# Gated attention over 16 batches: x's statistics summed by ScalarE, and the last batch's attention split between two engines

### What does this kernel compute?

```python
xn = _ln(x, ln_w, ln_b)                      # mean and variance of each row of 512
q = softmax(reshape(xn @ Wq + bq, (b, t, h, dh)), axis=-1)
k = softmax(reshape(xn @ Wk + bk + (1 - mask) * -1e6, (b, t, h, dh)), axis=1)
v = reshape((xn @ Wv + bv) * mask, (b, t, h, dh))
att = einsum('bnhd,bnhl->bhdl', k, v)
y = reshape(einsum('bnhd,bhdl->bnhl', q, att), (b, t, d))
scale, shift = split(silu(cond) @ W_emb + b_emb, 2)
hh = _ln(y, ln2_w, ln2_b) * (1 + scale) + shift
out = x + silu(hh) @ W_out + b_out
```

### What was edited?

For batches from the third on, the mean and the variance of x are no longer taken by VectorE (bn_stats and bn_aggr), but by ScalarE, in two passes over each tile that sum along the row with an accumulator: a scaled copy for the mean, and the square of x less the mean for the variance. They stand ahead of the normalisation of that batch, and GpSimd's small operations on them stand after its residual add. In the second batch, ScalarE's and GpSimd's lists are ordered anew, and W_out's scaling moves from ScalarE to GpSimd. In the last batch, the high part of attention is computed straight from its sum, and the copies to the other half of the partitions go to ScalarE; q's sums and reciprocals are taken tile by tile between the y tiles; three of four modulations are ScalarE's, and one VectorE's. ScalarE's v_high goes before h_high there. Declarations of tiles and semaphores are left out below.

```diff
@@ -14,6 +14,8 @@
 X_SCALE = 2.0 ** 10
...
+X_ROOT = 1 / (X_SCALE * math.sqrt(512))
 EXP_SHIFT = 12 * math.log(2.0)
...
@@ -382,28 +389,43 @@
             nc.gpsimd.memset(minus_scale[:], -X_SCALE).then_inc(const_ready, 1)
+            nc.gpsimd.memset(x_eps[:], EPS * X_SCALE ** -2).then_inc(const_ready, 1)
+            nc.gpsimd.memset(x_unroot[:], 1 / X_ROOT).then_inc(const_ready, 1)
             pool.wait_ge(ident_clear, 1)
...
-            def rstd_of_x(n):
...
-                pool.wait_ge(xhat_ready, NT * n)
-                pool.wait_ge(xmv_ready, NT * (n + 1))
+            def rstd_of_x1():
...
+                pool.wait_ge(xhat_ready, NT)
+                pool.wait_ge(xmv_ready, NT * 2)
                 nc.gpsimd.tensor_tensor(x_var[:], x_mv[:, :, 1], eps[:], ALU.add).then_inc(xvar_ready, 1)
                 nc.gpsimd.tensor_tensor(x_neg[:], x_mv[:, :, 0], minus_scale[:], ALU.mult).then_inc(xneg_ready, 1)
+                pool.wait_ge(xvar_ready, 1)
+                nc.gpsimd.tensor_tensor(x_root[:], x_var[:], half_power[:], ALU.pow).then_inc(xroot_ready, 1)
+                pool.wait_ge(xroot_ready, 1)
+                nc.gpsimd.tensor_tensor(x_rstd[:], x_root[:], x_scale[:], ALU.mult).then_inc(xrstd_ready, 1)
+                pool.wait_ge(xneg_ready, 1)
+                nc.gpsimd.tensor_tensor(x_off[:], x_root[:], x_neg[:], ALU.mult).then_inc(xrstd_ready, 1)
...
+            def rstd_of_x(n):
...
+                pool.wait_ge(xhat_ready, NT * n)
+                pool.wait_ge(xmean_ready, NT * (n - 1))
+                nc.gpsimd.tensor_tensor(x_neg[:], x_mean[:], x_unroot[:], ALU.mult).then_inc(xneg_ready, 1)
+                pool.wait_ge(xsquare_ready, NT * (n - 1))
+                nc.gpsimd.tensor_tensor(x_var[:], x_square[:], x_eps[:], ALU.add).then_inc(xvar_ready, 1)
                 pool.wait_ge(xvar_ready, n)
-                nc.gpsimd.tensor_tensor(x_root[:], x_var[:], half_power[:], ALU.pow).then_inc(xroot_ready, 1)
-                pool.wait_ge(xroot_ready, n)
-                nc.gpsimd.tensor_tensor(x_rstd[:], x_root[:], x_scale[:], ALU.mult).then_inc(xrstd_ready, 1)
+                nc.gpsimd.tensor_tensor(x_rstd[:], x_var[:], half_power[:], ALU.pow).then_inc(xrstd_ready, 1)
                 pool.wait_ge(xneg_ready, n)
-                nc.gpsimd.tensor_tensor(x_off[:], x_root[:], x_neg[:], ALU.mult).then_inc(xrstd_ready, 1)
+                pool.wait_ge(xrstd_ready, 2 * n + 3)
+                nc.gpsimd.tensor_tensor(x_off[:], x_rstd[:], x_neg[:], ALU.mult).then_inc(xrstd_ready, 1)
             def rstd_of_x0(pair):
                 lanes = slice(2 * pair, 2 * pair + 2)
-                pool.wait_ge(const_ready, 4)
+                pool.wait_ge(const_ready, 6)
                 pool.wait_ge(x0var_ready, 2 * pair + 2)
@@ -470,24 +492,26 @@
                 k_low(0, 1)
-                rstd_of_x(1)
+                rstd_of_x1()
                 k_low(0, 2)
...
                 for t in range(NT):
...
                 for t in range(NT):
                     q_low(0, t)
-                weight_low("o", wo_raw, wo_hi, wo_lo, wolo_ready)
+                pool.wait_ge(wscale_ready, 4)
+                for f in range(NF):
+                    nc.gpsimd.tensor_tensor(wo_raw[:, f, :], wo_raw[:, f, :], w_scale["o"].to_broadcast([P, D]),
+                                            ALU.mult).then_inc(wscaled_ready, 1)
+                rstd_of_x(2)
                 k_low(1, 0)
                 k_low(1, 1)
-                rstd_of_x(2)
                 k_low(1, 2)
...
                 for t in range(NT):
                     x_low(2, t)
-                pool.wait_ge(bias_loaded, 16 * 3)
-                residual(0)
+                weight_low("o", wo_raw, wo_hi, wo_lo, wolo_ready)
             def body(i):
                 if i > 1:
@@ -501,10 +525,13 @@
                 for t in range(NT):
                     q_low(i, t)
-                    if t == (NT - 1 if i == 1 else 0) and i + 2 < B:
-                        rstd_of_x(i + 2)
+                    if i == 1:
+                        pool.wait_ge(bias_loaded, 16 * 3)
+                        residual(0, (t,))
                 if i < B - 1:
                     residual(i)
+                if i + 2 < B:
+                    rstd_of_x(i + 2)
                 if i == B - 2:
@@ -512,10 +539,13 @@
             for i in range(1, B):
                 body(i)
-            for t in range(NT):
-                last_rstd(t)
-            for t in range(NT - 1):
-                last_h_low(t)
+            last_rstd(0)
+            last_rstd(1)
+            last_rstd(2)
+            last_h_low(0)
+            last_rstd(3)
+            last_h_low(1)
+            last_h_low(2)
...
         def _(act):
@@ -535,9 +565,6 @@
                 if m == "q":
                     act.wait_ge(part_done["q"], 1)
-                elif m == "o":
-                    for f in range(NF):
-                        act.wait_ge(whi_ready, 3 * NF + f + 1)
                 for f in blocks:
@@ -552,6 +579,21 @@
                     for n in range(NT):
...
                 nc.scalar.activation(x_split[:, t, HI], xhat[:, t, :], ACT.Copy).then_inc(xhi_ready, 1)
...
+            def x_sums(n):
...
+                act.wait_ge(x_loaded[n % NX], 16 * ((n + NX - 1) // NX))
+                for t in range(NT):
+                    if n < 4:
+                        act.wait_ge(xplo_ready, NT * (n - 2) + t + 1)
+                    else:
+                        act.wait_ge(xlo_ready, xlo_count(n - 1, t))
+                    nc.scalar.activation(xhat[:, t, :], xin[:, n % NX, t, :], ACT.Copy, scale=-X_ROOT / D,
+                                         accum_out=x_mean[:, t:t + 1]).then_inc(xmean_ready, 1)
+                for t in range(NT):
+                    act.wait_ge(xmean_ready, NT * (n - 2) + t + 1)
+                    nc.scalar.activation(xhat[:, t, :], xin[:, n % NX, t, :], ACT.Square, scale=X_ROOT, bias=x_mean[:, t:t + 1],
+                                         accum_out=x_square[:, t:t + 1]).then_inc(xsquare_ready, 1)
             def x_normalise(n, t):
                 if n == 0:
@@ -562,12 +604,8 @@
                     if n >= 2:
                         act.wait_ge(x_turned, x_turned_count(n - 1))
-                if n < 2:
-                    pass
-                elif n < 4:
-                    act.wait_ge(xplo_ready, NT * (n - 2) + t + 1)
-                else:
-                    act.wait_ge(xlo_ready, xlo_count(n - 1, t))
+                if n >= 2:
+                    act.wait_ge(xsquare_ready, NT * (n - 2) + t + 1)
                 nc.scalar.activation(xhat[:, t, :], xin[:, n % NX, t, :], ACT.Identity, scale=x_rstd[:, t:t + 1],
@@ -668,6 +706,14 @@
+            def last_att_across():
...
+                act.wait_ge(att_ready, B)
+                for e in range(2):
+                    lanes, others = slice(e * DH, (e + 1) * DH), slice((1 - e) * DH, (2 - e) * DH)
+                    nc.scalar.activation(att_twice[others, HI, :, e, :], att[lanes, :, :], ACT.Copy).then_inc(attcross_ready, 1)
+                att_low_across(B - 1)
...
             def att_low_across(i):
                 for e in range(2):
@@ -705,16 +751,27 @@
                 att_low_across(0)
-                weight_hi("o", wo_raw, wo_hi)
-                weight_scaled("o", wo_raw, wo_raw)
-                k_parts(1)
-                for t in range(NT):
-                    x_split_high(2, t)
+                x_sums(2)
+                k_exp(1, 0)
+                k_exp(1, 1)
+                k_high(1, 0)
+                k_exp(1, 2)
+                k_high(1, 1)
+                k_exp(1, 3)
+                k_high(1, 2)
+                k_high(1, 3)
+                for f in range(NF):
+                    act.wait_ge(wscaled_ready, NF * 3 + f + 1)
+                    nc.scalar.activation(wo_hi[:, f, :], wo_raw[:, f, :], ACT.Copy).then_inc(whi_ready, 1)
+                x_split_high(2, 0)
+                x_split_high(2, 1)
+                v_high(1, 0)
+                x_split_high(2, 2)
+                v_high(1, 1)
+                x_split_high(2, 3)
             def body(i):
                 if i == 1:
-                    v_high(1, 0)
-                    v_high(1, 1)
                     half_tanh(0, 0)
@@ -737,15 +794,22 @@
                     for t in range(NT):
-                        h_high(i - 1, t)
-                        v_high(i, t)
-                for t in range(NT):
+                        if i < B - 1:
+                            h_high(i - 1, t)
+                            v_high(i, t)
+                        else:
+                            v_high(i, t)
+                            h_high(i - 1, t)
+                for t in range(NT):
+                    if i == B - 1 and t == 3:
+                        last_att_across()
                     q_exp_high(i, t)
                 if i + 1 < B:
...
                 if i + 2 < B:
+                    x_sums(i + 2)
```

(121 more changed lines are left out.)

### What does the profiler show before the change?

The page is one execution under the profiler, slowest core; times in us unless marked ns, Lnnn a source line. Parts: engine busy times, 40 slices in busy tenths (PEclk is TensorE's granted clock), DMA queues, the critical chain, the costliest instruction groups (busy, mean ns, idle before and its releaser), DMA issues.

```text
span 798.7 us, 14806 instructions
## 1 busy us (share of the span) xinstructions
PE 755.4 (95%) x5279; PEld 371.1 (46%) x5279; DVE 734.7 (92%) x1397; ACT 523.6 (66%) x1241; POOL 409.5 (51%) x408
## 2 busy tenths in 40 slices
PE   6997889899999999999999999999999999999977
PEld 3453344344544444454444445444444544444443
DVE  6899999899998999999999999999999999999897
ACT  5788574775847567585756758575675857574644
POOL 1664954554635446463545646354564635457532
PEclk9999999999999999999999999999999999999999
DMA  9884675867577775756767685676858567474542
GB/s 312 299 173 111 130 128 156 151 160 146 130 156 152 172 153 148 161 118 174 147 171 154 146 162 123 172 147 167 156 149 158 124 172 147 113 158 107 93 66 106
DMA packets 288195, 121.21 MB, mean 152 GB/s; under 512 B 263581, under 2 KB 264297, under 8 KB 288121
## 3 DMA queue, kind: packets, MB, share of 16 engines
q1 hardware_dynamic: 287984, 120.17, 66.5%
q10 hardware_dynamic: 136, 0.10, 0.0%
HBM read 38.38 MB, written 16.84 MB: 69 GB/s over the span
## 4 chain that ended last, share of the span: by engine, by line
DVE 59%; ACT 28%; issue 6%; PE 5%; DMA 2%; POOL 0%; DVEq 0%; ACTq 0%; SPq 0%; POOLq 0%
ACT q L651 15%; DVE v_split L979 6%; DVE yhat L994 5%; DVE kT L961 5%; DVE y_stats L1069 5%; ACT kq_split L655 5%; DVE yhat L1064 5%; DVE att_twice L1051 4%; DVE yhat L987 4%; DVE xh_split L814 3%; DVE xin L1059 3%; DVE v L974 3%; DVE x_stats L799 3%; DVE h L999 3%; ACT h L619 2%
## 5 line engine op out<-in xcount | busy, mean ns | idle before, releaser
L1305 PE MATMUL bank<-wq_hi,xT 128*128 128x512 f16 x512 | 157.1, 382 | 5.2 <-DVE v L974 5.1
L1305 PE MATMUL bank<-wo_hi,hT 128*128 128x512 f16 x512 | 156.1, 380 | 4.4 <-DMA hT<-xh_split 2.6
L1305 PE MATMUL bank<-wv_hi,xT 128*128 128x512 f16 x504 | 153.8, 382 | 3.5 <-DVE yhat L1064 3.5
L448 POOL TENSOR_TENSOR kq_split<-kT,kq_split 128x512 f16<-128x512 f32 x64 | 80.8, 1269 | 129.2 <-ACT kq_split L638 129.1
L1305 PE MATMUL bank<-xT,wk_hi 128*128 128x512 f16 x480 | 142.8, 379 | 0.0
L651 ACT ACTIVATE q<-q,q_bias 128x64 f32<-128x64 f32 x512 | 128.6, 334 | 16.5 <-DVE q_bias L1009 16.4
L631 ACT ACTIVATE kT<-kT,k_bias 128x512 f32<-128x512 f32 x64 | 45.7, 715 | 132.1 <-DVE k_bias L970 132.1
L452 POOL TENSOR_TENSOR kq_split<-q,kq_split 128x512 f16<-128x512 f32 x64 | 74.3, 1160 | 100.2 <-ACT kq_split L655 100.2
L444 POOL TENSOR_TENSOR xh_split<-h,xh_split 128x512 f16<-128x512 f32 x60 | 75.4, 1268 | 49.5 <-ACT xh_split L626 49.5
L1305 PE MATMUL bank<-wq_lo,xT 128*128 128x512 f16 x256 | 97.6, 381 | 0.0
L1305 PE MATMUL bank<-wo_lo,hT 128*128 128x512 f16 x256 | 97.3, 380 | 0.0
(11 more groups left out here) (203 smaller groups left out, 1376.0 us busy)
## 6 DMA issues: line engine op xcount, KB each, us to landing
xin<-in_x SPq DMA_DIRECT2D x15, 1024.0 KB, 5.3
out<-xin SPq DMA_DIRECT2D x15, 1024.0 KB, 5.0
mod_all<-mod_rows_scratch SPq DMA_DIRECT2D x15, 512.0 KB, 4.4
mask_raw<-in_mask_BxSx_fk SPq DMA_DIRECT2D x16, 256.0 KB, 5.6
xin<-in_L_cond_W_emb SPq DMA_DIRECT2D x2, 1024.0 KB, 14.6
xin<-in_x SPq DMA_DIRECT2D x4, 256.0 KB, 3.8
h<-in_L_cond_Wk SPq DMA_DIRECT2D x4, 256.0 KB, 5.7
q<-in_L_cond_Wv SPq DMA_DIRECT2D x1, 1024.0 KB, 8.6
```

The lines of the kernel that those rows point to most:

```text
L448: nc.gpsimd.tensor_tensor(k_split[:, f, LO], kT[:, f, :], k_split[:, f, HI], ALU.subtract).then_inc(klo_ready, 1)
L1305: last = nc.tensor.matmul(dst, left, right, start=(n == 0), stop=(n == len(pairs) - 1))
```

### How fast was the old version?

| | before |
|---|---|
| median of 3 runs | 800.88 us (800.86 to 801.61) |
| profiled execution | 800.67 us, span 798.7 us |
| TensorE (PE) busy | 755.4 us, 95% |
| VectorE (DVE) busy | 734.7 us, 92% |
| ScalarE (ACT) busy | 523.6 us, 66% |
| GpSimd (POOL) busy | 409.5 us, 51% |
| mean granted TensorE clock | 0.994 of full speed |

### What did the forecast say?

The prediction took TensorE as the bound, though not quite all the time, with VectorE 92% busy behind it. 800.9 us less 10, 2.5 and 1 gave 787.4, taken as 788.5 for small new waits; range 783 to 796.

### What happened to the run time?

Faster: a run takes 2.7% less time than it did.

The changed kernel takes 779.50 us (median of 4 runs, 778.88 to 779.58) against 800.99 us before: 21.5 us less, a ratio of 0.9729 (0.9712 to 0.9745). The prediction said 788.5 us, with 783 as its lower bound.

What follows compares the result with a forecast made beforehand.

Steps and rivals of the forecast that it cites:

- ScalarE's new passes fit into its wait for k's bias: Steady batches: eight passes (6.1 us) and GpSimd's operations (1.5 us) nearly fit into ScalarE's 8.9 us wait per batch.
- The rival: Steady batches: ScalarE's 7.6 us overrun its first wait, VectorE stalls, 0.5 us lost in each of 13: 807 us; slower 0.08.
- The relief: Steady batches: x's statistics leaving VectorE, four of 681 ns and four of 158 ns, about 3.3 us a batch.
- the second batch's term: Second batch: about 1 us less, from the 2.6 us wait for hT.
- the steady batches': Steady batches: most of TensorE's 9.2 us waits for attention's low part and 2.4 us for v come back, say 10 us.
- what was held back: Whole kernel: small new waits give some gain back, so 788.5 us was taken instead of 787.4.
- the last batch's term: Last batch: of TensorE's 4.8 us wait for attention's copies, about 2.5 us less, by moving a q sum and overlapping copies.

### Why was the prediction right in its direction and wrong in its size?

**Main cause of the outcome.** VectorE paced the steady batches before, TensorE does after. With x's statistics off VectorE, the distance from one attention product to the next falls from 46.53 to 45.32 us, and TensorE is busy for all of the 45.32. That is 13.0 us from the third batch's attention product to the last one's; another 7.4 us fall in the two batches ahead of it. With the four bn_stats and four bn_aggr a batch put back on VectorE, unused, the kernel took 787.0 us instead of 779.5 and the distance was 46.02; with two bn_stats put back, 777.8 us and 45.32. So VectorE's load is worth 0.70 us of the 1.21, and about half of the relief gave the same distance. The other 0.51 us is an overlap with GpSimd that the change happened to undo (below).

**Right: whose work to take away, and the direction; half right: what bounds.** The prediction called TensorE the bound, with VectorE close behind it. The chain that ended last was VectorE's for 59% and TensorE's for 5%. But the prediction also said that TensorE's idle time ends on VectorE, that ScalarE's new passes fit into its wait for k's bias (8.9 us a batch), and that the time falls. ScalarE's eight passes take 5.4 us in the trace (4 of 0.61 and 4 of 0.71), under the estimated 6.1, and its wait for k's bias fell from 115.4 to 18.6 us. The kernel before with these passes added and their results unused took 801.5 us against 801.3: the new work is free. The rival, ScalarE late and VectorE stalled on v's high part, did not happen: that wait is 15.7 us in 13 batches, 17.0 before. The relief was taken as 3.3 us a batch, counting four bn_aggr at 158 ns each; four in a row take 0.38 us, so it is 3.1.

The sum came to 12.4 us less (13.5, and 1.1 held back) where 21.5 were measured. Of the 9 us missed, 6.4 are the second batch's term, 3.0 the steady batches' and 1.1 what was held back; the last batch's term was 1.7 too large.

**Wrong: the size of the steady gain, 10 us where it was 13.** The step took it from TensorE's idle time ahead of y, 0.77 us a batch, and ahead of v. The distance between products shows 1.21. A pipelined matmul is shown as busy for 0.38 us while the next one starts 0.22 us after it, so a stop hides part of its cost in the busy time of the last matmul before it. In the changed kernel a batch with a shown wait of 0.72 us is 0.87 longer than its neighbours. And before, a second wait, 0.2 us in most batches, stood ahead of the attention product, which the prediction left out:

```profile
PE bank L1481 <- issue: 3.6, 12, 0.8
```

Thirteen times 1.21 would be 15.7 us; 13.0 were measured, mainly because three distances in the changed kernel are above 45.32 us (by 2.4 in all). Start-to-start distances of a repeated stage give the loss; the waits give its cause.

**Missed whole: contention between VectorE and GpSimd.** 0.5 of the 1.21 us is not the statistics' work, as it stayed away when that work was put back. Before, VectorE's low part of x took 1.34 us in every batch, since GpSimd's low part of k, started 0.4 us ahead, lay over it; alone it takes 0.68. In the changed kernel it takes 0.69: VectorE reaches it 1.1 us earlier in the batch, and GpSimd's instruction starts 0.8 us behind it. With the statistics back on VectorE, unused, ScalarE's sums and GpSimd's operations on them, one behind the other, make ScalarE 1.0 us later, and GpSimd's instruction again misses it. Delaying ScalarE with eleven unused passes and nothing else made the kernel before 2.1 us faster (799.3 against 801.4), with that instruction at 0.69 us. It was 0.24 us a batch and not 0.5, since GpSimd's instruction now lay over a small one of VectorE's, which took 0.42 us longer; 0.66 less 0.42 is 0.24. The same contention is why VectorE's busy time fell by 1.2 us for 3.1 us of work taken off: in the changed kernel GpSimd lies over its silus, which take 4.7 us a batch instead of 2.7. With two bn_stats put back they take 3.6, and VectorE's busy time is the same 42.47 us. The rows of the changed kernel, VectorE's first:

```profile
454.61 1.31 DVE L1064 SCALAR_TENSOR_TENSOR h<-h,yhat 128x512 f32<-128x512 f32 x1
455.84 0.74 DVE L1039 SCALAR_TENSOR_TENSOR v<-bank,scal,bv_all 128x512 f32<-128x512 f32 x1
456.50 1.25 DVE L1064 SCALAR_TENSOR_TENSOR h<-h,yhat 128x512 f32<-128x512 f32 x1
...
454.21 1.16 POOL L470 TENSOR_TENSOR kq_split<-kT,kq_split 128x512 f16<-128x512 f32 x1 [1.66 <-ACT kq_split L676]
```

The silu's inputs both lie in SBUF, and it takes 1.3 us. The v row between, with one input from a bank, takes its usual 0.74. The Trainium skill says so on the page "SBUF — State Buffer", section "Who interferes with whom": "A DVE instruction with two SBUF inputs contends with a GpSimd instruction that reads SBUF". The trace agrees, and 1.31 less the 0.68 that a silu takes alone (0.63) is about the time that GpSimd's instruction still ran (0.76). It also fits that the second instruction to start is the longer one: where VectorE started first, GpSimd's low part of k took 1.53 us instead of 1.16.

**Wrong: the second batch, 1 us where it was 7.4.** The prediction took only the 2.6 us wait for hT. In the stretch from the first to the third attention product TensorE also waited 5.1 us for v and 3.5 for y's first tile, and VectorE had the statistics of three batches in it. After, the waits for v and hT are gone, 2.6 us for y's first tile are left, and a wait of 2.8 for attention is new. With the second batch alone put back into its old order, the third batch's statistics on VectorE included, the third product started 4.3 us later. The other 2.9 us stayed; they probably go with the two batches' statistics that ScalarE kept, but no run took those alone. That kernel took 780.7 us, only 1.2 over the changed one, for two reasons. The changed kernel later has three batches above the floor (45.97, 46.25, 46.19 us) and the other has one. And in the last batch TensorE's clock fell in the changed kernel and not in the other, which makes its last stretch 1.4 us shorter. What sets the three batches was not tried.

**Wrong: the last batch, 2.5 us where it was 0.8.** The wait for attention did fall, from 4.8 to 2.9 us, near what was said. The step that failed is that the end would come earlier by as much. From the first y matmul to the end the last batch is 1.2 us longer than before (29.8 against 28.6). Two turns wait for normalised tiles (0.80 and 0.57 us, none before), and only part of that is made up at hT (0.80 us of waits against 1.77). The clock is the smaller part: it fell behind the wait in both kernels, and the first turn comes 8.3 us after the first y matmul against 7.9. VectorE's list behind the first y tile was ordered anew, with q's sums and reciprocals among the tiles; which piece makes the tiles late was not separated. With the last batch alone put back as before, the stretch behind the last attention product was 0.65 us longer. The kernel took 1.7 us more, but the rest of that is TensorE's clock near the third batch, which fell to 0.62 for 4.5 us in that kernel and not in the changed one.

### What carries over to other kernels?

When two engines are both over 90% busy, busy time does not say which of them paces. Before, TensorE was busy for 45.55 us of a batch of 46.53 and VectorE for 43.65, and yet the chain ran on VectorE. Measure the distance between repeats of a stage, and put half and all of the work back: taking work off the pacing engine pays only until the other's floor (45.32 us here), and here about half of the relief would have done. An instruction of VectorE with two SBUF inputs whose duration is 1.3 us in one place of the batch and 0.7 in others is a sign of GpSimd beside it. Here a shift of GpSimd's start alone was worth 0.24 us a batch. And work taken off VectorE can bring an instruction with two such inputs under GpSimd's, so part of the relief is lost. Idle time of a third engine is the place to move work to, but its new lateness moves the engines behind it, for better or worse.

### What was not expected of the hardware?

GpSimd beside it makes even a VectorE instruction of two elements a lane slow: with eleven unused passes on ScalarE, k's maximum (128x2) started 0.59 us into GpSimd's low part of k, took 0.58 us instead of 0.16, and ended with it.

TensorE's clock after a stop of about the same length was not the same. The first 4.5 us from the first y matmul of the last batch, in the changed kernel (behind a wait of 2.87 us), and with half of VectorE's statistics put back (behind one of 2.96 us, from the same instructions):

```profile
747.90:752.40 4.50, 4.46 (x41) 2.26 (x42) 3.93 (x10) 2.62 (x9) 1.67 (x2) 0.62 0.22 42
```

```profile
746.50:751.00 4.50, 4.47 (x63) 2.85 (x64) 3.93 (x10) 2.60 (x9) 1.68 (x2) 1.00 0.22 42
```

The first was granted 0.62 of full speed on average, part of it at the lower of the two levels of 1.2 and 2.4 GHz, and issued 41 matmuls; the second kept 1.00 and issued 63. From the first y matmul to the first turn that is 8.3 us against 6.6, and to the end of the span 29.8 against 28.9. The length of the stop does not sort the cases: in the same place the clock also fell behind 4.81 us (the kernel before) and 4.31 us (the last batch as before), and it stayed at 1.00 behind 3.23 us (all statistics put back). In the third batch it fell to 0.62 behind a stop of 2.76 us in one kernel and stayed at 1.00 behind 2.77 in another. That is 1 to 2 us of the whole time, as much as several of the differences above. It is not all of what the half put back gains in the profiled runs (777.7 against 775.4 us): 1.5 of these 2.3 us are there at the last attention product already, with one distance above the floor (45.84 us) where the changed kernel has three. What decides which of the two happens was not tried.
